# Output stage in place: results over x1 in 20 buffers, each refilled once its store has landed

**Profiler page.** The page is one execution under the profiler, slowest core; times in us unless marked ns, Lnnn a source line. Parts: engine busy times, 40 slices in busy tenths (PEclk is TensorE's granted clock), DMA queues, the critical chain, the costliest instruction groups (busy, mean ns, idle before and its releaser), DMA issues.

```text
span 1973.0 us, 65778 instructions
## 1 busy us (share of the span) xinstructions
PE 1745.3 (88%) x28602; PEld 848.8 (43%) x28602; DVE 1542.0 (78%) x2489; ACT 1210.0 (61%) x1220; POOL 866.3 (44%) x538
## 2 busy tenths in 40 slices
PE   3999999999999999999999999999999994434444
PEld 2555555555555555555555555555555552000000
DVE  3688888888888888888888888888888876666667
ACT  2466666666666666666666666666666654666678
POOL 4455555555555555555555555555555542000000
PEclk9999999999999999999999999999999996555555
DMA  7244444444444444444444444445333223999999
GB/s 173 75 123 124 127 128 130 130 130 130 127 126 127 127 127 127 127 126 127 129 130 130 130 130 130 130 130 138 91 88 87 57 66 130 387 423 423 423 369 314
DMA packets 100245, 318.04 MB, mean 161 GB/s; under 512 B 11104, under 2 KB 45024, under 8 KB 86688
## 3 DMA queue, kind: packets, MB, share of 16 engines
q1 hardware_dynamic: 100000, 314.19, 52.9%
HBM read 191.99 MB, written 122.16 MB: 159 GB/s over the span
## 4 chain that ended last, share of the span: by engine, by line
PE 82%; DMA 10%; ACT 5%; DVE 2%; SPq 1%; issue 1%; POOL 0%; ACTq 0%; POOLq 0%; DVEq 0%
PE conv L459 77%; DMA out_dram<-Y 5%; PE sums L483 3%; DMA out_dram<-S 2%; ACT Y L646 2%; DMA out_dram<-F 2%; PE stat L472 1%; SPq L427 1%; ACT S L646 1%; ACT F L646 1%; ACT Y L654 1%; DMA XA<-in_x 1%; ACT S L654 0%; DVE Y L939 0%; DMA MB<-mask_dram 0%
## 5 line engine op out<-in xcount | busy, mean ns | idle before, releaser
L459 PE MATMUL conv<-XH,wst 64*64 64x496 f16 (+3 forms) x18432 | 1058.7, 378 | 2.5 <-DVE wst L872 2.5
L459 PEld LDWEIGHTS conv<-XH,wst 64*64 64x64 f16 x18432 | 532.0, 107 | 508.4 <-issue 53.6
L689 POOL TENSOR_TENSOR X<-X,H 128x1024 f32<-128x1024 f32 x128 | 360.7, 2818 | 610.0 <-DVE H L800 610.0
L459 PE MATMUL conv<-XL,wst 64*64 64x496 f16 (+3 forms) x9216 | 546.6, 379 | 0.0
L459 PEld LDWEIGHTS conv<-XL,wst 64*64 64x64 f16 x9216 | 264.0, 107 | 222.3 <-issue 2.4
L572 ACT ACTIVATE F<-conv,both 128x1024 f32<-128x1024 f32 x128 | 154.3, 1205 | 314.2 <-PE conv L459 314.2
L582 ACT ACTIVATE S<-conv,both 128x1024 f32<-128x1024 f32 x128 | 154.3, 1205 | 311.5 <-PE conv L459 306.8
L816 DVE SCALAR_TENSOR_TENSOR Y<-MB,Y 128x1024 f32<-128x1024 f16 x128 | 285.6, 2266 | 2.4 <-DMA MB<-mask_dram 2.4
L538 PE MATMUL conv<-MA,wst 32*128 32x512 f16 x256 | 131.1, 616 | 158.2 <-ACT Y L646 74.4
L680 POOL TENSOR_TENSOR XL<-XN,XH 128x1024 f16<-128x1024 f32 x128 | 261.1, 2063 | 14.9 <-ACT XH L564 14.9
L696 POOL TENSOR_TENSOR pw<-ve,power 128x4 f32<-128x4 f32 x67 | 131.1, 1957 | 155.7 <-DVE ve L784 155.7
(11 more groups left out here) (116 smaller groups left out, 1234.4 us busy)
## 6 DMA issues: line engine op xcount, KB each, us to landing
X<-in_x SPq DMA_DIRECT2D x128, 512.0 KB, 6.6
x_dram<-X SPq DMA_DIRECT2D x52, 1024.0 KB, 5.8
X<-x_dram SPq DMA_DIRECT2D x34, 1024.0 KB, 11.8
XA<-in_x SPq DMA_DIRECT2D x128, 256.0 KB, 7.4
MB<-mask_dram SPq DMA_DIRECT2D x128, 256.0 KB, 4.0
out_dram<-Y SPq DMA_DIRECT2D x64, 512.0 KB, 8.1
out_dram<-F SPq DMA_DIRECT2D x32, 512.0 KB, 8.1
out_dram<-S SPq DMA_DIRECT2D x32, 512.0 KB, 8.5
```

Of the source, the lines that this page charges most:

```text
L459: last = mm(square(to)[:, top:bottom, left:right], wst[rows_of(from_half), TAPS * wpart + tap, outs], source.rearrange("p (a b) -> p a b", ...
L689: nc.gpsimd.tensor_tensor(at, at, pixels(H, h), ALU.add).then_inc(s["x1_ready"], 1)
```

**Old kernel.**

| | before |
|---|---|
| median of three runs | 1976.18 us |
| profiled execution | 1974.79 us, its span 1973.0 us |
| busy over the span: TensorE, VectorE, ScalarE | 88%, 78%, 61% |
| output DMA over the chain that ended last | Y 5%, S 2%, F 2% |
| HBM read, written | 191.99 MB, 122.16 MB |
| `out_dram` issues | 128 of 512 KB, median 8.1 us (Y, F) and 8.5 us (S) to landing |

**Task.**

```python
x = x + minGRU(conv3x3(group_norm(x)))   # recurrence over the 64 steps; its result is x1
v = group_norm(x1)
m = (v summed over channels) != 0        # mask of each pixel
inv = 1 / sqrt(masked variance of v over all images + 1e-3)   # per channel
out = x1 + where(m, v * inv, v)
```

**Patch.** Results and gains part. The gain goes into one of two buffers (`F`, `S`), and VectorE and ScalarE write the result over x1 itself, from where it is stored. `Y` no longer holds results; its two halves take x1 of two more early groups, so that `EARLY` is 8 and `KEPT` 20. Those two fetches are issued behind the load of `MA`. A refill now waits for the store of the group that had the buffer, and SyncE issues it three groups later (`FETCH_LAG`), behind the store of the current group. ScalarE waits for VectorE's read of the gain two groups before, and no longer for a store.

```diff
-EARLY = 6
+EARLY = 8
+FETCH_LAG = 3
...
-        out_stored = [sem(f"out_stored{n}") for n in range(4)]
+        out_stored = [sem(f"out_stored{n}") for n in range(KEPT)]
...
-        def results(p):
-
-            return (F[:, :, :], S[:, :, :], Y[:, 0:TILES, :], Y[:, TILES:2 * TILES, :])[p % 4]
+        def gains(p):
+
+            return (F, S)[p % 2]
...
+            for n in range(6, 8):
+                sp.wait_ge(s["sq_done"], NT - TILES * (7 - n))
+                fetch_early(n)
+
             def fetch_x1(p):
-                sp.wait_ge(s["t_done"], TILES * (p - KEPT + 1))
+                sp.wait_ge(out_stored[p % KEPT], 32 * (p // KEPT))
                 sp.dma_start(x1_flat(p), x1_dram[group_at(p)]).then_inc(back_in[p % KEPT], 16)
...
-                    sp.dma_start(images_of(out_v, At(None, group_at(p)), image), results(p)[rows_of(image)])\
-                        .then_inc(out_stored[p % 4], 16)
+                    sp.dma_start(images_of(out_v, At(None, group_at(p)), image),
+                                 x1_flat(p)[rows_of(image)].rearrange("c (k x) -> c k x", k=TILES))\
+                        .then_inc(out_stored[p % KEPT], 16)
 
             for p in range(GROUPS):
-                if p + KEPT < GROUPS:
-                    fetch_x1(p + KEPT)
                 put(p)
+                if 0 <= p - FETCH_LAG < GROUPS - KEPT:
+                    fetch_x1(p - FETCH_LAG + KEPT)
...
-                    if k == 0 and p >= 4:
-                        act.wait_ge(out_stored[p % 4], 32 * (p // 4))
-                    nc.scalar.activation(results(p)[:, k, :], conv[:, n % 3, :], ACT.Identity,
+                    if p >= 2:
+                        act.wait_ge(s["t_done"], TILES * (p - 2) + k + 1)
+                    nc.scalar.activation(gains(p)[:, k, :], conv[:, n % 3, :], ACT.Identity,
...
-                at = results(p)[:, 1, :]
+                at = x1_tile(p, 1)
...
-                    at = results(p)[:, k, :]
-                    v.scalar_tensor_tensor(at, x1_tile(p, k), kept_of(g, K_MEAN + k), at, ALU.subtract, ALU.mult)\
+                    at = x1_tile(p, k)
+                    v.scalar_tensor_tensor(at, at, kept_of(g, K_MEAN + k), gains(p)[:, k, :], ALU.subtract, ALU.mult)\
                         .then_inc(s["t_done"], 1)
                 dve.wait_ge(s["t_done"], TILES * p + 1)
-                at = results(p)[:, 0, :]
+                at = x1_tile(p, 0)
```

More of the change, by code:

```diff
@@ L219, in early_group @@
                     flat(XH)[:, 0:TILES * PX], flat(XL)[:, 0:TILES * PX],
-                    Tc[:, :, :].rearrange("p k x -> p (k x)"), H[:, :, :].rearrange("p k x -> p (k x)"))[n]
+                    Tc[:, :, :].rearrange("p k x -> p (k x)"), H[:, :, :].rearrange("p k x -> p (k x)"),
+                    Y[:, 0:TILES, :].rearrange("p k x -> p (k x)"),
+                    Y[:, TILES:2 * TILES, :].rearrange("p k x -> p (k x)"))[n]
         def x1_flat(p):
@@ L426, in put @@
                 for image in range(2):
-                    sp.dma_start(images_of(out_v, At(None, group_at(p)), image), results(p)[rows_of(image)])\
-                        .then_inc(out_stored[p % 4], 16)
+                    sp.dma_start(images_of(out_v, At(None, group_at(p)), image),
+                                 x1_flat(p)[rows_of(image)].rearrange("c (k x) -> c k x", k=TILES))\
+                        .then_inc(out_stored[p % KEPT], 16)
             for p in range(GROUPS):
-                if p + KEPT < GROUPS:
-                    fetch_x1(p + KEPT)
                 put(p)
-            for stored in out_stored:
-                sp.wait_ge(stored, 32 * (GROUPS // 4))
+                if 0 <= p - FETCH_LAG < GROUPS - KEPT:
+                    fetch_x1(p - FETCH_LAG + KEPT)
+            for n, stored in enumerate(out_stored):
+                sp.wait_ge(stored, 32 * len(range(n, GROUPS, KEPT)))
         @block.tensor
```

**After the run.** Faster: a run takes 0.82% less time than it did.

After the change the kernel takes 1959.32 us (median, 1957.46 to 1960.51), and the kernel before took 1975.82 us in the same set of runs: ratio 0.9918, 95% interval 0.9902 to 0.9933, or 16.5 us less. The profiled execution has a span of 1957.7 us against 1973.0.

A forecast was written before the change was run, and what follows sets the result against it. The DMA queue was taken to pace the output stage; 3.5 us from two fetches moved ahead and about 4 us from tail and gap made about 8 us, giving 1967 us, with 1954 to 1974 holding it 8 times in 10.

The forecast's parts named there:

- the two fetches: Output stage: two 1 MB fetches issued before it, in idle DMA time, were to save 3.5 us.
- up to 10 us more: Output stage's stores: if deeply queued stores run faster than 330 GB/s, up to 10 us more would be gained.
- the rate of the tail: After the last fetch: stores alone at the drain's 3.18 us a group instead of ScalarE's 3.25; with the gap, about 4 us.
- the closed gap at the end of the fetches: Where fetches end: the gap closes as results are ready early; about 4 us together with the faster tail, an estimate.
- The way to the slower side: Output stage: a fetch waiting for a store three groups back delays later stores, 0.2 us on 64 groups, about 1981 us.

**Why the prediction was right, and which terms were mis-sized.**

**The main cause.** The kernel became 16 us faster because compute no longer waits for stores. In the middle of the output stage the DMA sets the pace, and VectorE and ScalarE now use their idle time there to work ahead, as far as fetched x1 reaches. When the fetches end, the results of the last 17 groups are ready before their turn, and their stores go out from a full queue at 420 GB/s. Before, the last 73 us ran at 313 GB/s, with ScalarE busy 59.04 us of them; after, the last 57.7 ran at 393. With ScalarE made to wait again for the store of four groups before, and nothing else changed, the kernel took 1971.87 us instead of 1959.32: 12.6 us of the gain were gone (10.8 in the traces, from the first store of the output stage to the end). With compute ahead but at most two groups' stores in the queue in the tail it took 1969.45 us; with at most five, 1960.85. The full queue that the lead makes possible is about two thirds of the gain; the two fetches taken out of the stage are the rest.

**Direction and range: right.** The forecast was 1967 us, with 1954 to 1974 for the range. The mechanism that it named (fetches taken out of the stage, compute that runs ahead, a tail paced by DMA) is what the runs show, and the condition under which it allowed up to 10 us more, that deeply queued stores run faster than 330 GB/s, held. That condition stood in the range and not in the sum, and the forecast itself missed by 7.7 us: the tail and the fetches were priced 12 us too low together, and a start that was left out took 4 us of this back.

**Mis-sized: the rate of the tail.** The prediction took the drain behind the last ScalarE work, 330 GB/s with a DMA share of 1.00, for the rate that stores alone can reach, and so gave the tail 3.18 us a group, and the faster tail with the closed gap at the end of the fetches about 4 us. A store-only tail with a full queue takes 2.50 us a group, and from 1900 us on the kernel lost 14.9 us less than before, where lost means the time that the DMA would have saved at 423 GB/s. Of these, 11.1 came back as a loss when ScalarE was made to wait for the stores again (15.2 us lost instead of 4.1); the other 4 stayed, and belong to the results in place with their new order of stores and fetches, which cost as much at the start. The share was misread: it says that packets are under way on all 16 engines, not that the engines move all they can. Stores alone showed shares of 0.99 to 1.00 at 325 to 342 GB/s with two groups queued, and 1.03 at 420 GB/s with five. When the kernel before ran at 330 GB/s, from 1965 to 1970 us, ScalarE had done its last work and only the stores of the last groups were left in the queue.

The Trainium skill, "DMA: Bandwidth & Descriptors", section "Where 436 GB/s comes from", says that for transfers between HBM and SBUF the HBM side, about 358 GB/s, binds; it gets this figure as half of what an HBM stack gives two cores. A reader could have taken the 313 to 330 GB/s of the tail before the change for that limit. The traces of this kernel, which runs on one core, disagree: 423 GB/s for stores and fetches together, over 200 us, and 420 for stores alone, over 20 us.

**Mis-sized: the two fetches.** They were priced at 3.5 us, as two groups that go from 4.95 us to the store pace of 3.2. With stores at 2.50 us it is 2 x (4.95 - 2.50) = 4.9 us. With only six early groups, as before the change, the kernel took 1964.27 us instead of 1959.32, 5 us more.

**Left out: the start.** Before, a fetch went out ahead of the first store; now the first comes after the stores of four groups, at 1690.31 us. The first 22 us of the output stage ran at 278 GB/s where there were 355, a loss of about 4 us. All seven traces with the new order of stores and fetches show it (7.6 to 7.9 us lost at the start, against 3.6), whether ScalarE ran ahead or not. A part of the reason may be that ScalarE makes only one group in 3.2 us there, 1.05 MB / 3.22 us = 326 GB/s; no run changed the start alone, so this is not shown. The new order gave about as much back at the end: with both gains undone at once (six early groups, and ScalarE waiting for stores) the kernel took 1.0010 times (1.0000 to 1.0019) the time before.

**The way to the slower side: seen, harmless.** A fetch that waits for a store three groups back was to hold up later stores. SyncE does wait, up to 3.2 us at a fetch, but the DMA stays at 423 GB/s from 1700 to 1900 us: a fetch issued there lands 17.3 us later, so that much work lies ahead of it in the queue.

**Writing in place**, with its new order of refills, saves nothing by itself: with six early groups and ScalarE waiting for stores, but results still in place, the kernel took 1975.96 us, beside 1974.29 for the kernel before in the same set. It gave the room: results no longer need `Y`, which holds two more early groups, and 20 buffers take the place of four for finished results.

**What to carry to other kernels.**

A stage bound by DMA that ends in stores alone should enter that end with its results ready and several stores queued: let the engines use their idle time in the DMA-bound part to run ahead, and give results as many buffers as that takes. Before a rate is taken for the DMA's limit, look at how much was queued: the GB/s of a stretch with a deep queue is the reference, not a share of 1.00. And fetches that move into idle DMA time save their full price at the DMA's rate (here about 5 us for two of 1 MB), while a stage that starts with stores alone can give some of it back (here about 4 us).

**What the runs showed of the hardware that was not expected.**

- A DMA share near 1.00 stands at very different rates: stores of 512 KB from 64 partitions moved 325 to 342 GB/s with at most two groups (four such DMAs) queued and 420 GB/s with five, with shares of 0.99 to 1.00 and 1.03. What keeps the engines' packets open longer when little is queued is not settled.
- SyncE takes about 2.9 us to issue the two stores of one group when it issues back to back in the tail, more than the 2.50 us that the DMA needs to move them. It is no fixed price: in the middle of the stage two such stores took between 1.25 and 3.5 us to issue, and what sets it is not settled. Over 17 groups the backlog hides it; a much longer tail of such stores would, by an estimate from these rows, fall to about 1.05 MB / 2.9 us = 360 GB/s. That wasn't tried.
